# One of four tiles of a subtract goes from VectorE to GpSimd

## The edit

GpSimd gets one instruction more in a step: after it has issued the four gathers of a block, it waits for the gathers of the block before to land and subtracts the kept image from tile 3 of that block. VectorE's subtract covers tiles 0 to 2. ScalarE waits for both before its squares. In the last steps, where no new block is classified, VectorE subtracts all four tiles; the first of these steps still takes a block whose fourth tile GpSimd did.

```diff
--- before.py
+++ after.py
@@ -117,6 +117,7 @@
         s_cchain = sem("s_cchain")
         s_centre = sem("s_centre")
         s_delta = sem("s_delta")
+        s_apart = sem("s_apart")
         s_dist = sem("s_dist")
         s_alpha = sem("s_alpha")
         s_y = sem("s_y")
@@ -233,6 +234,10 @@
         def blend_place(b, j, u):
 
             return ring_group(b, j) * U + u + 2 if u < 2 else ring_group(b, j, 1) * U + u - 2
+
+        def apart_place(b, j, u):
+
+            return ring_group(b, j) * U + u + 3 if u < 1 else ring_group(b, j, 1) * U + u - 1
 
         def rows_place(b, j, u):
 
@@ -328,6 +333,12 @@
                         pool.indirect_dma_start(blend[:, u, t, :], None, table,
                                                 bass.IndirectOffsetOnAxis(place[:, t:t + 1], 0)
                                                 ).then_inc(s_gather[u], 16)
+                if live(b, j, u, GATHER + 1) and not tail(b, j, u):
+
+                    slot = (u + 3) % U
+                    pool.wait_ge(s_gather[slot], landed(T * ((b * GROUPS + j) - RING_GROUPS + (u + 3) // U + 1) - 1))
+                    kept = image[:, bass.ds(apart_place(b, j, u), 1)].rearrange("p a t c -> p (a t) c")
+                    nc.gpsimd.tensor_tensor(blend[:, slot, T - 1], blend[:, slot, T - 1], kept[:, T - 1], ALU.subtract).then_inc(s_apart, 1)
 
             schedule(pool, step, end_in_full=True)
 
@@ -373,6 +384,8 @@
                 if live(b, j, u, BLEND):
                     n = i - BLEND
                     act.wait_ge(s_delta, done(n))
+                    if not (tail(b, j, u) and not (isinstance(j, int) and j == 0 and u == 0)):
+                        act.wait_ge(s_apart, done(n))
                     halves = 2 if tail(b, j, u) else 1
                     for half in range(halves):
                         part = slice(half * T // halves, (half + 1) * T // halves)
@@ -444,7 +457,9 @@
                     slot = (u + 2) % U
                     dve.wait_ge(s_gather[slot], landed(T * ((b * GROUPS + j) - RING_GROUPS + (u + 2) // U + 1) - 1))
                     dve.wait_ge(s_kept, done(n))
-                    nc.vector.tensor_tensor(blend[:, slot], blend[:, slot], blended(b, j, u), ALU.subtract).then_inc(s_delta, 1)
+                    mine = T if tail(b, j, u) and not (isinstance(j, int) and j == 0 and u == 0) else T - 1
+                    nc.vector.tensor_tensor(blend[:, slot, 0:mine], blend[:, slot, 0:mine], blended(b, j, u)[:, 0:mine],
+                                            ALU.subtract).then_inc(s_delta, 1)
                 if live(b, j, u, CONV):
                     n = i - CONV
```

## What the kernel has to compute

```python
sim = einsum('bchw,nc->bnhw', l2_normalize(features), l2_normalize(centroids))
idx = argmax(sim, axis=1)
mask = one_hot(idx, N, axis=1)
sum_x = einsum('bnhw,bchw->bnc', mask, features)
cent = sum_x / maximum(mask.sum((2, 3))[:, :, None], 1.0)
delta = einsum('bnhw,bnc->bchw', mask, cent) - features
alpha = exp(-mean(square(delta), axis=1, keepdims=True))
x = features + alpha * delta
out = relu(einsum('bchw,oc->bohw', x, fc_w) + fc_b)
```

## Baseline

| | before |
|---|---|
| measured, median of three runs | 3,817.6 us |
| profiled execution: its own time | 3,815.01 us |
| profiled execution: span | 3,813.2 us |
| TensorE matmuls busy | 3,751.2 us, 98% |
| VectorE busy | 3,629.1 us, 95% |
| ScalarE busy | 3,133.5 us, 82% |
| GpSimd busy | 2,277.0 us, 60% |
| VectorE subtract of the blend, 512 of them | 622.9 us, mean 1,217 ns |
| GpSimd gathers, 1,924 of 128 rows in the main group | 1,889.5 us, mean 982 ns |

### One profiled run, no edit

How to read it: one execution, slowest core, us unless ns; L and a number is a source line. 1 busy time by engine, 2 the same in 40 slices (tenths; PEclk the granted TensorE clock), 3 DMA queues, 4 the chain that set the end, 5 groups by cost and what they waited for, 6 DMA issues and landing times.

```text
span 3813.2 us, 94864 instructions
## 1 busy us (share of the span) xinstructions
PE 3751.2 (98%) x26646; PEld 3411.6 (89%) x26646; DVE 3629.1 (95%) x9258; ACT 3133.5 (82%) x8250; POOL 2277.0 (60%) x2571
## 2 busy tenths in 40 slices
PE   9899999999999999999999999999999999999977
PEld 9899999999999999999999999999999999999955
DVE  7899999999999999999999999999999999999977
ACT  5688888888888888888888888888888888888887
POOL 0465666656666665666657566566665656666576
PEclk9999999999999999999999999999999999999999
DMA  5566766667666666666667666676666766666655
GB/s 154 165 215 208 223 217 217 217 210 224 218 216 216 213 217 211 222 217 216 217 208 227 214 218 215 210 223 218 216 217 212 223 216 216 215 214 218 207 187 183
DMA packets 378265, 807.45 MB, mean 212 GB/s; under 512 B 49712, under 2 KB 50304, under 8 KB 378240
## 3 DMA queue, kind: packets, MB, share of 16 engines
q1 hardware_dynamic: 279168, 537.28, 46.3%
q0 software_dynamic: 99072, 269.88, 20.8%
HBM read 537.22 MB, written 269.75 MB: 212 GB/s over the span
## 4 chain that ended last, share of the span: by engine, by line
PE 88%; DVE 3%; DMA 2%; issue 1%; ACT 1%; POOL 1%; DVEq 0%; ACTq 0%; POOLq 0%
PE conv_ps L589 22%; PE sim_ps L554 21%; PE conv_ps L594 11%; PE yt_ps L542 11%; PE xt_ps L572 10%; PE sum_bank L515 6%; PE sum_bank L517 6%; DMA blend<-centre_table,index 2%; DVE blend L447 1%; ACT square L380 1%; POOL blend L328 1%; DVE blend L491 0%; DMA blend<-centre_table,rows 0%; DVE found L473 0%; DVE y_lo L457 0%
## 5 line engine op out<-in xcount | busy, mean ns | idle before, releaser
L328 POOL DMA_INDIRECT blend<-centre_table,rows x1924 | 1889.5, 982 | 551.4 <-issue 528.5
L554 PE MATMUL sim_ps<-class_t,stage 128*128 128x80 f32 x7792 | 931.8, 273 | 1.1 <-DMA stage<-in_x_dram 1.1
L554 PEld LDWEIGHTS sim_ps<-class_t,stage 128*128 128x128 f32 x7792 | 909.5, 192 | 2.1 <-DVE class_t L425 0.9
L589 PE MATMUL conv_ps<-y_hi,w_hi 128*128 128x512 f32 x2048 | 858.8, 419 | 9.9 <-ACT y_hi L366 9.9
L491 DVE SCALAR_TENSOR_TENSOR blend<-blend,alpha,image 128x256 f32<-128x256 f32 x2048 | 855.8, 476 | 10.6 <-ACT alpha L385 10.0
L380 ACT ACTIVATE square<-blend 128x256 bf16<-128x256 f32 x2048 | 831.1, 427 | 25.7 <-DVE blend L447 24.4
L358 ACT ACTIVATE result<-conv_ps,bias 128x512 f32<-128x512 f32 x1024 | 647.5, 683 | 225.7 <-PE conv_ps L594 225.4
L589 PE MATMUL conv_ps<-y_hi,w_lo 128*128 128x512 f32 x2048 | 810.7, 396 | 0.0
L391 ACT ACTIVATE image<-xt_ps 128x1024 f32 (+1 forms) x495 | 508.1, 1027 | 337.0 <-PE xt_ps L572 335.4
L457 DVE TENSOR_TENSOR y_lo<-yt_ps,y_hi 128x512 fp32r<-128x512 f32 x1024 | 658.6, 685 | 1.9 <-ACT y_hi L366 1.9
L447 DVE TENSOR_TENSOR blend<-blend,image 128x1024 f32<-128x1024 f32 x512 | 622.9, 1217 | 38.2 <-DMA blend<-centre_table,index 28.5
(11 more groups left out here) (71 smaller groups left out, 3980.2 us busy)
## 6 DMA issues: line engine op xcount, KB each, us to landing
out_dram<-result SPq DMA_DIRECT2D x512, 512.0 KB
stage<-in_x_dram SPq DMA_DIRECT2D x496, 512.0 KB, 4.7
blend<-centre_table,rows POOLq DMA_INDIRECT x1924
blend<-in_x_dram SPq DMA_DIRECT2D x16, 512.0 KB, 3.7
blend<-centre_table,index POOLq DMA_INDIRECT x124
centre_table<-centre POOLq DMA_DIRECT2D x16, 80.0 KB, 2.0
blend<-in_L_conv_fc_w_dram SPq DMA_DIRECT2D x1, 256.0 KB, 4.2
blend<-in_L_conv_centroids_dram SPq DMA_DIRECT2D x1, 80.0 KB, 2.0
```

Of the source, the lines that this page charges most:

```text
L328: pool.indirect_dma_start(blend[:, u, t, :], None, table, bass.IndirectOffsetOnAxis(place[:, t:t + 1], 0)).then_inc(s_gather[u], 16)
L554: last = nc.tensor.matmul(sim_of(b, j, u)[:, t, :], stage_of(b, u)[:, k, t * P:(t + 1) * P], class_t[:, k, :], start=(k == 0), stop=(k == ...
L589: nc.tensor.matmul(conv_ps[:, o], w[:, k, o * P:(o + 1) * P], y_hi[:, k], start=(k == 0 and w is w_hi), stop=False)
```

## A guess before measuring

The prediction took TensorE to set the steady pace at 7.26 us per block and added only 14 changes of image at 3.6 us, 50 us in all. It forecast 3,866 us, range 3,832 to 3,920.

## Measured

New time over old: 1.0388, so slower.

The changed kernel takes 3,967.0 us (median of five runs, 3,957.1 to 3,971.2) against 3,817.6 us before: ratio 1.0388, 95% interval 1.0377 to 1.0399. That is 149.4 us slower. 3,866 us was forecast, with a range that ended at 3,920.

A forecast was written before the change was run, and what follows sets the result against it.

The forecast's parts named there:

- TensorE sets the steady pace, and 0.30 us less of VectorE's subtract buys next to nothing: Steady blocks: TensorE's unbroken chain takes 7.26 us per block, so no wait there ends with VectorE's saved 0.30 us.
- GpSimd's subtract takes 0.6 to 1.2 us and GpSimd keeps up: Steady blocks: subtract estimated at two to four times VectorE's 0.30 us, against GpSimd's 1.82 us wait per block for TensorE.
- At a change of image ScalarE gets its fourth tile 4.3 us late, and 14 changes cost 50 us: Subtract queued behind four gathers: 3.1 us reaches TensorE's transposes, plus 0.5 us for delayed copies; 14 x 3.6 = 50 us.
- the steady blocks were put down as free: Steady blocks: GpSimd should still keep up and the change buys next to nothing, so no steady cost entered the sum.
- a worse way: Steady blocks: GpSimd's subtract and VectorE hold each other up at the buffers, 0.4 us on 414 blocks, adding 165 us.

## Afterwards

### Why the prediction was wrong

The main cause of the slowdown is that GpSimd's subtract holds up VectorE's multiply-adds (four in a block, which blend the centres into the kept image) in the steady blocks: 153 of 2,048 took over 1.4 us, where none had taken over 0.54 before, and the blocks away from the changes of image (all but an image's last and its first two) grew by 84.5 us of the 145.8 us that the 14 inner images lost. The second cause, the late subtract at a change of image, cost 41.2 us by experiment and 61.3 us in the blocks around it. The prediction had the second and left the first out of its sum.

- **TensorE sets the steady pace, and 0.30 us less of VectorE's subtract buys next to nothing: right.** With that quarter of the subtract left out and nothing put in its place, the kernel took 3,822.1 us against 3,819.1 for the kernel before, measured alongside (ratio 1.0009, interval 0.9999 to 1.0018).
- **GpSimd's subtract takes 0.6 to 1.2 us and GpSimd keeps up: right.** Its median was 0.742 us, and GpSimd still waited 358.8 us for TensorE ahead of its copies of row indices (592.6 us before). The estimate took VectorE's 0.30 us two to four times without a row for that factor; it came out at about 2.5.
- **At a change of image ScalarE gets its fourth tile 4.3 us late, and 14 changes cost 50 us: the mechanism was right.** At one change in the trace ScalarE waited 4.38 us and TensorE's weight loads 3.43 us; over the 14 changes ScalarE's wait was about 4.4 us at six and 3.3 us at eight. With the subtract put ahead of the wait for the new centres, and nothing else altered, the time fell from 3,967.0 to 3,925.8 us. The sum itself comes to 3,868 us (3,817.6 + 50), 2 us off the stated 3,866, which decides nothing. The price has a part that I had not seen: behind such a stall, in which TensorE's matmuls were busy for 0.73 of 3.70 us, the granted clock read 0.50, that is 1.2 GHz, from 1,117 to 1,120 us. Over the run it averaged 0.991, and 0.998 once the stall was taken out.
- **The step that failed: the steady blocks were put down as free.** The sum took GpSimd's spare time (1.82 us per block) as enough, and named a mutual hold-up "at the buffers", 0.4 us on 414 blocks, only as a worse way outside the range. It does occur, though not at buffers. When GpSimd's subtract met the fourth multiply-add, that took 1.56 us instead of 0.48, while x_lo, VectorE's subtract that splits the pixels and reads one input from PSUM, kept 1.22 us beside the same subtract. Over the trace all 192 multiply-adds that overlap GpSimd's subtract took 0.95 us or more, and none of the 233 x_lo that overlap it took over 1.23 us. VectorE had little room: it was busy for 2,913.5 of 3,000 us in the steady stretch before, so 0.21 us of a block of 7.26 us was idle, and the change freed 0.24 us (1,217 ns to 980 ns in that stretch). A hold of 1.08 us is more than this 0.45 us, and TensorE waits for the difference, by this estimate 0.63 us. Every other block was held, over long stretches: two took 15.11 us instead of 14.52, which is 0.59 us more.

Two runs bear on this cause apart from the change of image. With the subtract moved behind the first gather, only 9 multiply-adds were held, 1.03 us at most, and blocks 8 to 25 of an image went from 7.54 to 7.31 us (7.26 before). VectorE's own subtract was then held instead, up to 1.49 us where it takes 0.95, which is a hold of 0.54 us at most. The kernel still took 3,945.0 us, since GpSimd then waited 418.5 us for gathers to land and was late at the changes of image. With the order of the change's steady steps kept, the subtract put ahead of the wait for the new centres and a small GpSimd copy ahead of each subtract, the holds stayed below 0.6 us each, and the time was 3,850.0 us instead of the 3,925.8 us without the copy, with more work on GpSimd. So in the steady blocks it isn't GpSimd's work that costs, but how long a full VectorE is held. The kernel before with an unrelated GpSimd subtract, for which no other engine waits, took 3,855.6 us and had multiply-adds of up to 1.62 us: the hold needs no shared buffer and no semaphore between the two.

The Trainium skill, in "SBUF — State Buffer", section "Who interferes with whom", states that a VectorE instruction with two SBUF inputs contends with a GpSimd instruction that reads SBUF. The traces agree in which instructions suffer: the multiply-add reads two tiles of SBUF and was held for 1.08 us, x_lo reads one and was not. The Trainium skill, in "SBUF — State Buffer", section "SBUF: two separate sides", states that whichever of the two starts first has the shared pair of ports for its whole instruction while the other blocks. With the small copy ahead of the subtract the records agree: all 213 held multiply-adds began after the subtract, and the 313 that overlap it but began first took 0.51 us at most. In the changed kernel, where the subtract stands right behind a gather, they differ: 182 of the 192 held multiply-adds had begun before it by the records, and the measurement decides.

Still open: the 29.9 us that remain with both causes reduced (3,850.0 against 3,820.1 for the kernel before, measured alongside; 213 holds of about 0.5 us remain in that kernel), and how the subtract locks onto the multiply-adds in every other block. A hold comes out at about 0.5 or 1.1 us, and why it begins ahead of the subtract's record right behind a gather isn't shown.

### What to carry to other kernels

Work moved to GpSimd isn't priced by GpSimd's free time alone: look at which VectorE instruction it will run beside, count how many of that one's inputs lie in SBUF, and compare the length of the GpSimd instruction with VectorE's idle time in that stage, knowing that the hold can be longer than the record (1.08 us for 0.74 us here). Ask where in the queue the new instruction stands when its engine waits for something rare, here the centres of an image; whatever stands behind that wait comes late. Taking 0.30 us a block from an engine that didn't set the pace bought nothing here, and an experiment that moves an instruction ahead of its data's landing measures that wait instead: with the subtract ahead of the four gathers of its step, GpSimd waited 914.7 us for landings.

### What the runs showed of the hardware that was not expected

- A hold was longer than the recorded instruction: the fourth multiply-add grew by 1.08 us beside a GpSimd subtract recorded at 0.74 us.
- It works the other way as well. In the kernel before, 112 gathers began while VectorE's subtract of the blend was running, and 96 of them took over 1.2 us; of the other 1,936 it was 14. Where VectorE's blend subtract, with two SBUF inputs, had begun at 1997.24 us, the gather that GpSimd issued at 1997.30 us took 1.98 us, where others take 0.95:

```profile
1997.30 1.98 POOL L328 DMA_INDIRECT blend<-centre_table,rows  x1 [0.30 <-issue]
```

- A small extra GpSimd copy ahead of each subtract made a kernel 75.8 us faster (3,925.8 to 3,850.0 us): the longest multiply-add fell from 1.61 to 1.01 us.
